# Alternating the expert layer's gate and up matmuls with the down matmuls of an older unit

### What does this kernel compute?

```python
logits = h @ Wr + br
vals, idx = top_k(logits, 2)
scores = softmax(vals)
gu = minimum(einsum('bsh,ehf->bsef', h, Wgu) + bgu, 7.0)
gate, up = gu[..., :192], maximum(gu[..., 192:], -7.0)
act = (up + 1.0) * gate * sigmoid(1.702 * gate)
down = einsum('bsei,eih->bseh', act, Wd) + bd
out = sum(take(down, idx) * scores)      # h is [16, 37, 192]
h = layernorm(h + out)
```

### What was edited?

`gate_up(u)` takes an older unit and issues one of its down matmuls behind each of its own ten. Down matmuls beyond ten follow behind. This is done for the first due unit of each step up to 20; a second due unit still follows as before. The wait for the older unit's `hid_lo` now stands behind the first gate matmul. In `DOWN` four of the five steps at which the distance shrinks move: 12, 14, 17, 19, 21 become 13, 16, 18, 20, 21. The matmuls and their operands are the same.

```diff
-        DOWN = (7, 7, (12, 14, 17, 19, 21))
+        DOWN = (7, 7, (13, 16, 18, 20, 21))
+        WOVEN = 20
...
-            def gate_up(u):
+            def gate_up(u, older=None):
+
+                beside = down_matmuls(older) if older is not None else 0
...
-                    mm.then_inc(done, 1)
+                        if k == 4:
+                            mm.then_inc(done, 1)
+                        if 5 * which + k < beside:
+                            down_matmul(older, 5 * which + k)
+                for j in range(10, beside):
+                    down_matmul(older, j)
...
+            def down_matmuls(u):
+
+                part, t = units[u]
+                return (5 if t == 0 else 3) * (PARTS[part][1] - PARTS[part][0])
+
+            def down_matmul(u, j):
+
                 part, t = units[u]
                 a, b = PARTS[part]
...
+                terms = 5 if t == 0 else 3
+                i, k = a + j // terms, j % terms
+                if j == 0:
+                    if u < UNITS - LO_ON_DVE:
+                        pe.wait_ge(hid_lo_done, u + 1)
+                    else:
+                        pe.wait_ge(hid_lo_last, u - (UNITS - LO_ON_DVE) + 1)
+                rows = LAST if i == TILES - 1 else P
+                if k < terms - 3:
+                    if i == TILES - 1 and k == 0:
+                        pe.wait_ge(y2_done, 2)
+                    pe.matmul(acc(i), route_st[:, i * P:i * P + rows], (bd_hi, bd_lo)[k][:],
+                              start=(k == 0 and i != 1), stop=False, skip_group_check=True)
+                    return
+                k -= terms - 3
+                cols = slice((i - a) * P, (i - a) * P + rows)
+                h, wt = ((hid_hi, experts_hi), (hid_lo, experts_hi), (hid_hi, experts_lo))[k]
+                mm = pe.matmul(acc(i), h[:, u % RING, cols], wt[:, t // TL, down_weights(t)],
+                               start=False, stop=(t == FT - 1 and k == 2), skip_group_check=True)
+                if k == 2:
                     mm.then_inc(down_ps, 1)
+
+            def down(u):
+                for j in range(down_matmuls(u)):
+                    down_matmul(u, j)
...
             for u in range(LAST_STEP):
-                if u < UNITS:
+                downs = due(u, DOWN)
+                if u <= WOVEN:
+                    gate_up(u, downs[0] if len(downs) else None)
+                    downs = downs[1:]
+                elif u < UNITS:
                     gate_up(u)
...
-                for v in due(u, DOWN):
+                for v in downs:
                     down(v)
```

More of the change, by code:

```diff
@@ L1227, in spreads @@
                           start=True, stop=True).then_inc(spread_ps, 1)
-            def down(u):
+            def down_matmuls(u):
+                part, t = units[u]
+                return (5 if t == 0 else 3) * (PARTS[part][1] - PARTS[part][0])
+            def down_matmul(u, j):
                 part, t = units[u]
                 a, b = PARTS[part]
[L1232 to L1250, removed]
```

### Where does the old version spend its time?

One profiled execution on the slowest core, in us unless ns is written; L12 is line 12 of the kernel. 1 busy time (PEld: TensorE's weight loads), 2 busy tenths in 40 slices (PEclk: granted clock), 3 DMA queues, 4 the chain that ended last, 5 costly groups with the idle time before them and its releaser, 6 DMA issues.

```text
span 120.4 us, 2668 instructions
## 1 busy us (share of the span) xinstructions
PE 111.6 (93%) x943; PEld 105.3 (87%) x943; DVE 96.8 (80%) x243; ACT 70.8 (59%) x159; POOL 67.2 (56%) x70
## 2 busy tenths in 40 slices
PE   6989959999999999799899999999999999999930
PEld 2479959989999998689899999999999999999930
DVE  6649968978987758678958999996699999897661
ACT  4396656854666636975779566674445339824540
POOL 8797954993899868795051352342346553362300
PEclk9999999999999999999999999999999999999997
DMA  3999960006144543400000000016245300001002
GB/s 88 342 388 426 397 259 0 0 3 171 68 125 120 135 121 111 120 0 5 0 3 0 0 8 0 0 28 161 106 119 180 101 0 8 3 0 65 0 0 86
DMA packets 6061, 11.28 MB, mean 94 GB/s; under 512 B 712, under 2 KB 3232, under 8 KB 6048
## 3 DMA queue, kind: packets, MB, share of 16 engines
q1 hardware_dynamic: 6048, 11.12, 28.4%
HBM read 10.65 MB, written 0.47 MB: 92 GB/s over the span
## 4 chain that ended last, share of the span: by engine, by line
PE 75%; DMA 7%; ACT 4%; DVE 4%; SPq 4%; issue 2%; POOL 1%; DVEq 0%
PE bank L1203 26%; PE bank L1249 15%; PE bank L1065 7%; PE bank L1118 7%; DMA sel_raw<-sel 7%; PE bank L1102 5%; PE bank L1143 3%; SPq L334 2%; PE bank L1129 2%; PE bank L1097 2%; PE bank L1153 1%; ACT sel_sb L518 1%; PE bank L1226 1%; ACT L590 1%; PE bank L1165 1%
## 5 line engine op out<-in xcount | busy, mean ns | idle before, releaser
L449 POOL TENSOR_TENSOR hid_lo<-hid,hid_hi 128x256 fp32r<-128x256 f32 (+1 forms) x23 | 20.4, 894 | 29.2 <-ACT hid_hi L614 28.2
L419 POOL TENSOR_TENSOR experts_lo<-stage,experts_hi 128x704 fp32r<-128x704 f32 x12 | 20.1, 1682 | 5.8 <-ACT experts_hi L530 5.8
L600 ACT ACTIVATE silu<-bank,bg_scaled 128x256 f32<-128x256 f32 (+1 forms) x24 | 12.0, 501 | 10.3 <-PE bank L1203 10.2
L915 DVE SCALAR_TENSOR_TENSOR hid<-up,glu 128x256 f32<-128x256 f32 (+1 forms) x24 | 16.7, 695 | 0.9
L1249 PE MATMUL bank<-experts_hi,hid_lo 128*128 128x192 f32 (+1 forms) x60 | 16.2, 270 | 0.0
L1249 PE MATMUL bank<-experts_lo,hid_hi 128*128 128x192 f32 (+1 forms) x60 | 16.2, 269 | 0.0
L1249 PE MATMUL bank<-experts_hi,hid_hi 128*128 128x192 f32 (+1 forms) x60 | 16.1, 268 | 0.0
L614 ACT ACTIVATE hid_hi<-hid 128x256 fp32r<-128x256 f32 (+1 forms) x24 | 10.6, 447 | 9.1 <-DVE hid L915 8.2
L1203 PE MATMUL bank<-h_ahi,experts_hi 128*128 128x256 f32 (+1 forms) x48 | 15.0, 313 | 0.3 <-ACT silu L600 0.3
L888 DVE TENSOR_SCALAR up<-bank,bu 128x256 f32<-128x256 f32 (+1 forms) x24 | 12.5, 520 | 2.7 <-PE bank L1203 2.7
L1203 PE MATMUL bank<-h_bst,experts_lo 128*128 128x256 f32 (+1 forms) x48 | 14.3, 298 | 0.0
(11 more groups left out here) (168 smaller groups left out, 322.4 us busy)
## 6 DMA issues: line engine op xcount, KB each, us to landing
stage<-w_experts SPq DMA_DIRECT2D x12, 352.0 KB, 3.1
x_raw<-x_t SPq DMA_DIRECT2D x6, 296.0 KB, 5.2
spread<-route_dram SPq DMA_DIRECT2D x8, 168.0 KB, 3.6
sel_raw<-sel SPq DMA_DIRECT2D x1, 768.0 KB, 7.9
spread<-route_dram SPq DMA_DIRECT2D x8, 84.0 KB, 3.6
we_raw<-w_emb SPq DMA_DIRECT2D x1, 480.0 KB, 4.1
wqk_raw<-w_qk SPq DMA_DIRECT2D x1, 384.0 KB, 6.4
out<-result SPq DMA_DIRECT2D x2, 192.0 KB, 2.0
```

The costliest lines, as they stand in the source:

```text
L419: pool.tensor_tensor(experts_lo[:, lot, cols], stage[:, k % STAGES, :], experts_hi[:, lot, cols].bitcast(F32), ALU.subtract).then_inc(spli ...
L449: pool.tensor_tensor(hid_lo[:, r, 0:n], hid[:, r, 0:n], hid_hi[:, r, 0:n].bitcast(F32), ALU.subtract).then_inc(hid_lo_done, 1)
L600: act.activation(silu[:, u % RING, 0:n], bank[GATE_BANK[u % 2]][:, 0:n], ACT.Silu, bias=bg_scaled[:, t:t + 1], scale=ALPHA).then_inc(silu_ ...
L915: dve.scalar_tensor_tensor(out=hid[:, r, 0:n], in0=up[:, u % GU_RING, 0:n], scalar=1.0 - LIMIT, in1=glu[:, r, 0:n], op0=ALU.max, op1=ALU.m ...
```

### How fast was the old version?

| | |
|---|---|
| time, median of 3 runs | 122.76 us (122.2 to 124.59) |
| the profiled execution's own time | 122.19 us |
| its span | 120.4 us |
| TensorE matmul busy | 111.6 us (93%) |
| VectorE busy | 96.8 us (80%) |
| ScalarE busy | 70.8 us (59%) |
| GpSimd busy | 67.2 us (56%) |
| TensorE in the 4 us stretches from 62 to 114 us | 4.00 of 4.00 us each |
| VectorE from 90 to 94, 94 to 98, 98 to 102 us | 3.93, 3.93, 3.90 us |
| granted TensorE clock | 0.995 of full |

### What was predicted before the run?

TensorE was taken to bound the kernel from 62 to 114 us, matmuls end to end. The sum 122.76 - 1.2 - 0.2 + 0.4 was given as 120.8 to 122 us; it took 121.7 us, range 120.3 to 123.1.

### What happened to the run time?

Slower: a run takes 2.4% more time than it did.

The changed kernel takes 125.64 us (median of 4 executions, 125.50 to 125.90) against 123.16 us (median of 4, 122.20 to 124.59) for the kernel before: a ratio of 1.0235, with a 95% interval of 1.0174 to 1.0296. It is slower; whether by more than 2%, the interval leaves open. The forecast was 121.7 us in a range of 120.3 to 123.1. The profiled execution took 125.5 us, with a span of 123.7 us.

A forecast was written before the change was run, and what follows sets the result against it.

The forecast's parts named there:

- an alternated pair saves 0.018 us: Second part: a gate or up matmul plus a down matmul takes 0.156 + 0.09 instead of 0.156 + 0.108 us.
- the 1.2 us and 0.2 us of gain in the sum: 67 pairs in steps 12 to 20 save 1.2 us; 34 first-part pairs, at most 0.01 us each, say 0.2 us.
- New waiting: Earlier wait for unit 12's `hid_lo` and later routing spreads, with VectorE nearly full, add 0.4 us.
- The wait for unit 12's `hid_lo`: Step 17 asks for it behind its first matmul, starting some 0.8 us earlier than 91.87; `hid_lo` ends at 91.49 us.
- The strongest way to the other side: Alternation hides nothing; down waits delay several of steps 17 to 20 by 0.3 to 0.5 us each: 124.0 us, no separate chance.
- the 120.8 us at the lower end of its sum: Whole kernel: the lower end of the 120.8 to 122 us given as the sum, from which 121.7 was taken.

### Why was the prediction wrong?

It forecast 121.7 us, 1% faster; the kernel took 125.64 us against 123.16 us. Of those 2.5 us, 1.2 us are what the change does in the expert loop, and most of the rest comes from executions in which the clock fell ahead of the loop. With three dummy matmuls that kept the clock up in both kernels, the change made the kernel slower by 1.19 us (123.32 against 122.13 us), and in the traces the loop, from the start of step 3 to the end of the last down matmul, grew from 52.54 to 53.79 us.

**Main cause in the loop: what leaves TensorE for VectorE leaves later.** With down matmuls between gate and up, the results of gate and up are ready later in their step, and the routing spread behind them, a small matmul that lays out a unit's routing weights for VectorE, goes out 0.65 us later. VectorE (3.83 to 3.93 of 4 us busy in each stretch from 66 to 82 us and from 90 to 102 us in the kernel before) waits for them and cannot catch up: the spread of unit 11 kept it waiting 1.01 us before and 1.68 us after, and its operations behind that are back to back in both. The delay runs through `hid` and `hid_hi` to `hid_lo`, for which TensorE waits some steps on. Alternating in steps 11 to 16 alone cost 0.66 us of loop, and the same with the spread matmul put ahead of the block only 0.05 us; in the kernel before, moving nothing but these spreads back by 0.65 us cost 0.60 us. The new distances alone cost 0.03 us. These runs show the mechanism in six steps, where the loss came to light as a wait in step 21. The whole change loses its time in steps 10 and 17, and no run put the spreads first in all of it, so how much of its 1.25 us that would give back is not shown.

**The step that failed first: an alternated pair saves 0.018 us.** Kept apart, a gate or up matmul of 336 columns costs 0.156 us from start to start and a down matmul 0.108 us. The prediction took the 0.09 us between two starts, where gate and up give way to down, as the price of a down matmul in that place, and the rest as hidden. It is half of a price, as the timeline of the kernel before shows, from the first down matmul on:

```profile
93.26 0.25 PE L1245 MATMUL bank<-bd_hi,route_st 128*128 128x192 f32 x1
...
93.35 0.28 PE L1245 MATMUL bank<-bd_lo,route_st 128*128 128x192 f32 x1
93.38 0.19 PEld L1249 LDWEIGHTS bank<-experts_hi,hid_hi 128*128 128x128 f32 x1
93.47 0.28 PE L1249 MATMUL bank<-experts_hi,hid_hi 128*128 128x192 f32 x1
93.49 0.19 PEld L1249 LDWEIGHTS bank<-experts_hi,hid_lo 128*128 128x128 f32 x1
```

The next distance is 93.47 - 93.35 = 0.12 us, and the two make 0.105 us each, about what every down matmul costs. A load of 128 columns is followed by the next after 0.11 us (93.38 to 93.49). In the changed kernel the load for the long matmul begins when the short one begins (98.35 us), 0.09 us before the listed start of the long one, and the load behind it 0.11 us later (98.46 us). The start after that comes 0.18 us behind the long one instead of 0.156 us, so what the short matmul gives away the long one pays. Measured, the pair costs 0.263 us alternated, in the mean of the 56 pairs of a 336-column matmul and a down matmul of 128 tokens that no wait interrupts, and 0.156 + 0.108 = 0.264 us apart: nothing is hidden that was not hidden before, and the 1.2 us and 0.2 us of gain in the sum were zero. By the Trainium skill, page "TensorE: Matmul & The Clock Gate", section "LDWEIGHTS (loading the stationary operand)", a load takes a time in proportion to its columns; its formula gives 107 ns for 128 columns and 67 ns for 80, an estimate from the page. The 0.11 us of this trace agree with it for 128 columns; loads of 80 columns follow each other after 0.09 us here, more than the estimate.

**A term that was left out: the last tile.** Its 80 tokens make a short load, and a row of such down matmuls costs 0.09 us each (94.44 to 94.53 in the trace before). Alternated, the pair costs 99.76 - 99.49 = 0.27 us like any other, against 0.156 + 0.09. That is 0.02 us lost for each of the nine alternated matmuls of this tile in steps 18 to 20, together 0.2 us.

**New waiting was put at 0.4 us; it was 1.0 us, and for another reason in part.** The wait for unit 12's `hid_lo` behind the first gate matmul of step 17 was named, and it is there: 0.52 us from 94.35 to 94.87 us instead of 0.16, and 0.19 us to the next start instead of 0.09, together 0.45 us. It lasts although step 17 came 0.6 us later than before and not, as forecast, 0.8 us earlier, since `hid_lo` itself was 1.27 us late. The other 0.55 us were not seen: TensorE waits in step 10 for the routing of the second part (78.68 to 79.36 us, 0.68 us from one start to the next instead of 0.14), which VectorE finishes 0.6 us later (`route` ends at 79.30 - 64.46 = 14.84 us after the start of step 3, against 76.66 - 62.40 = 14.26 us). In step 7, the first with alternated matmuls, VectorE gets `up` 0.2 us later, and its next `glu` operation then takes 0.97 us instead of 0.59 us, as more of it falls beside a GpSimd operation. The timeline of VectorE and GpSimd in step 7, before and after:

```profile
71.21 0.74 POOL L449 TENSOR_TENSOR hid_lo<-hid,hid_hi 128x256 fp32r<-128x256 f32 x1 [0.81 <-ACT hid_hi L614]
71.64 0.59 DVE L902 SCALAR_TENSOR_TENSOR glu<-silu,spread 128x256 f32<-128x256 f32 x1
```

```profile
73.87 0.74 POOL L450 TENSOR_TENSOR hid_lo<-hid,hid_hi 128x256 fp32r<-128x256 f32 x1 [1.41 <-ACT hid_hi L615]
73.92 0.97 DVE L903 SCALAR_TENSOR_TENSOR glu<-silu,spread 128x256 f32<-128x256 f32 x1
```

At this size the operation takes 0.41 to 0.43 us wherever it starts with no GpSimd operation under way, and in both cases here it ends 0.28 us after GpSimd does. The Trainium skill, page "SBUF — State Buffer", section "Who interferes with whom", describes a pair of ports that GpSimd and VectorE take in turn, each for a whole instruction, and a VectorE operation with two inputs in SBUF as one that contends with GpSimd's reads; these two rows agree, and no run here took the GpSimd operation away. Steps 7 to 10 were not tried by themselves either, so this part of the cause, nearly half of the loss, rests on the traces.

The sum of the loop, by TensorE: 0.55 us in step 10, 0.45 us in step 17 and 0.2 us for the last tile make 1.2 us of the 1.25 us. The strongest way to the other side that the prediction gave has its first half right, that the alternation hides nothing. Its waits of 0.3 to 0.5 us a step in several of steps 17 to 20 came in step 17 alone, and the wait in step 10 was not in it, so its 124.0 us lie near the measured times in part by luck. The prediction's own terms add up to 121.76 us; nothing in them gives the 120.8 us at the lower end of its sum.

**The clock was not in the prediction.** In the profiled execution, TensorE's granted clock was 0.5, the level of 1.2 GHz, from 52.5 to past 55 us, and this cost 1.6 us. The code ahead of the loop is the same in both kernels, and the kernel before has such executions too: in 20 of 45 its mean clock was 0.982 or less and the median time 123.8 us, and in the other 25 the median was 122.2 us. The changed kernel had a mean clock of 0.986 or less in 7 of 8 executions, so its median carries the drop and that of the kernel before carries part of it. Whether the change makes the drop more frequent, or met it more often by chance, stays open; if it does, part of this loss is the change's as well. The counts lean to more frequent. In the kernels with a longer loop, 6 of 8 executions of the changed one, 6 of 10 with steps 11 to 16 alternated alone and 3 of 4 with late spreads had a mean clock of 0.982 or less. Besides the 20 of 45, it was 2 or 3 of 10 in each of three more runs whose loop was as long as before.

### What carries over to other kernels?

Before interleaving two kinds of matmuls, add up a whole period of starts, not the one distance at the seam: the time the first neighbour gives away may be paid by the second. Where another engine is over 95% busy, ask of every instruction that is moved back on the bottleneck engine who waits for its result; a single small matmul behind a longer block delayed a nearly full VectorE by 0.65 us, and the bottleneck paid for it as many as seven steps later. And compare stretches of two traces before comparing totals, since here 2.06 of the 3.3 us between the two traces lay in code that had not changed.

### What did the runs show of the hardware?

- TensorE's granted clock fell to 0.5 (1.2 GHz) near 52 us in both traces of the changed kernel and stayed at 1.00 there in both of the kernel before, whose other executions have mean clocks of both sorts. Ahead of it TensorE was busy 1.45 of the 2 us from 48 to 50 us, with idle time of 0.55 us, in a profiled execution of either sort. With three matmuls on zeros in that idle stretch, busy for the full 2 us, the clock stayed up in all 15 executions of two kernels, and the kernel before took 122.13 us with all executions inside 0.8 us, where without them they spread over 3.6 us. The Trainium skill, page "TensorE: Matmul & The Clock Gate", section "What's actually happening", says that activity of the engine is what lifts the throttle; the filled runs agree in that more activity kept the clock up.
- Loads of weights that follow each other start 0.11 us apart for 128 columns; neither alternating them with 336-column matmuls nor keeping them together changed the sum of a pair, 0.263 us against 0.264 us.
- ScalarE loads two function tables in the middle of the loop, 1.28 us each. With steps 11 to 16 alternated, a lateness of 0.67 us that had been hidden for seven steps came out behind these loads as a wait of TensorE; that it would have stayed hidden without them was not tried.
